# Temporal bottleneck with Strassen-Winograd products: the sums T3 and T1 computed on GpSimd instead of VectorE

## The chip, the cores and the metric

The kernel runs on one core of a Trainium2 chip. The metric is the device time of one execution in microseconds (us), as the median of several runs. Engines are named as the profile names them: PE is TensorE (its matmuls), PEld its weight loads, DVE is VectorE, ACT is ScalarE, POOL is GpSimd, SP is SyncE, which issues the DMAs of x and of the output.

## What is computed

`x` has the shape (128, 1024, 14, 14): 16 clips of T = 8 frames, 1024 channels, 14x14 positions. Cut to what matters, with the four depthwise convolutions over time written as they are:

```python
y = einsum('nchw,oc->nohw', x, w1) + b1                  # 1024 -> 512 channels
z = y with the 8 frames of a clip as the last axis
out = dwconv_t(z, wb1, bb1) + dwconv_t(z, wb2, bb2) \
    + dwconv_t(z, wb3, bb3) + dwconv_t(z, wb4, bb4)      # 1, 3, 5 and 7 taps over the frames
out = einsum('nihw,oi->nohw', out, w2) + b2              # 512 -> 1024 channels
return x + out
```

All inputs and the output are float32.

## The kernel before

**Tiling.** The 16 x 196 positions are cut into 49 units of 64 positions. A unit is 512 columns (8 frames x 64 positions). Channels lie on the 128 partitions: x has KB = 8 blocks of them, the hidden layer MB = 4. Four units of x lie in a ring in SBUF (`xs`); SP loads unit u + 4 into the slot of unit u once u's results, which are added into `xs` in place, are stored (`load` and `store`, L205 and L212).

**Precision.** Each float32 operand of a matmul is split in two: ACT writes the rounded high part (`q_hi`, L356 for operands of the first layer, L426 for those of the second), DVE the remainder (`q_lo`, L529 and L595). A product is then three matmuls (high x high, high x low, low x high). The pair `q_hi`, `q_lo` has two buffers, which alternate with each operand that PE takes.

**Two units together.** Unit 0 is handled alone. The other 48 go in 24 pairs (a, b), loop index p. For a pair the first layer is a 2x2 block product (rows: halves of the hidden channels; columns: the units a and b; the inner index: halves of the input channels), computed by the Strassen-Winograd scheme with seven products in place of eight. B11 and B21 are the two channel halves of unit a, B12 and B22 those of unit b. Its sums of x are

- T3 = B22 - B12 (needs only x),
- T2 = T3 + B11 (`S2_T2`, builds on T3),
- T4 = T2 - B21 (`A22_T4`, builds on T2),
- T1 = B12 - B11 (needs only x).

Each sum is made in two halves, h = 0 and h = 1, of 128 partitions x 1024 elements, into the same two places in turn: `yd[D21]` for h = 0 and `yd[Y_C]` for h = 1 (`T_AT`). So T2 may overwrite T3 only when T3 has been split, and T3 of the next pair may be written into `yd[D21]` only when the convolution result that lay there has been taken, and into `yd[Y_C]` only when the side taps of D12, which read it, are done.

**Order.** There is no scheduler: every engine has its instruction list written by hand, and semaphores tie them. On PE one pair is: A11_B11, A12_B21, then the second layer of the unit a of the pair before (`conv2`), S3_T3, `conv2` of the unit b of the pair before, S2_T2, A22_T4, S1_T1, S4_B22. A product is 24 matmuls, a `conv2` 96; the second half of a product's operand (h = 1) is waited for ahead of the seventh matmul.

**VectorE.** Beside the `q_lo` splits DVE computes the sums (`sum_t`, L539 to L556), adds product results to the hidden values (`add_y`, L562), applies the six taps beside the centre one (`side`, L589; each reads a hidden tile and its own output tile), splits them (`split_d`, L595), and adds the second layer's result and bias into x (`add_out`, L601). `sum_t` raises `t_ready`, on which ACT's split of the sum waits; DVE's split waits for ACT's.

The part of DVE's list ahead of the product S3_T3, for a pair that isn't the first, is: two `split_x`, side taps, four `split_d`, the side taps of D22 (8 instructions, then 4 behind the first `add_out`), `add_y11` twice, `sum_t(S3_T3, 0)`, side taps of D12, `split_t(S3_T3, 0)`, the last four side instructions of D12, `sum_t(S3_T3, 1)`, one `add_out`, `split_t(S3_T3, 1)`. The sums of T1 stand directly behind the splits of T4 (L762, L763), and the splits of T1 directly behind them.

**GpSimd.** It sums the taps and biases once at the start (L258 to L265) and does nothing after that.

Of the kernel before, what the change touches and what calls it, by code (L numbers as in the profile page):

```python
# [8 lines left out]
def bottleneck_kernel(nc, x, w1, w2, small, small_sizes, out):  # L9
    f32, f32r = mybir.dt.float32, mybir.dt.float32r  # L10
    ALU, ACT = mybir.AluOpType, mybir.ActivationFunctionType
# [6 lines left out]
    KB = C // P  # L18
    MB = HID // P
# [4 lines left out]
    RING = 4  # L24
# [3 lines left out]
    PAIRS = (UNITS - 1) // 2  # L28
    KH, MH = KB // 2, MB // 2
    PRODUCTS = 7  # L30
    A11_B11, A12_B21, S3_T3, S2_T2, A22_T4, S1_T1, S4_B22 = range(PRODUCTS)
# [3 lines left out]
    SIDES = 2 * len(SIDE_TAPS)  # L35
# [4 lines left out]
    def pieces(u):  # L40

        found, at, end = [], u * SPAN, (u + 1) * SPAN
        while at < end:
            n = min(end - at, HW - at % HW)
            found.append((at // HW, at % HW, n, at - u * SPAN))
            at += n
        return found

    def moved(u):

        return sum(2 * len(pieces(v)) for v in range(u % RING, u + 1, RING))
# [19 lines left out]
    def b_of(p, i):  # L71

        return 3 + PRODUCTS * p + i
# [5 lines left out]
    with ctx:  # L79
        def sb(name, shape, dt=f32):  # L80
            return ctx.enter_context(nc.sbuf_tensor(name, shape, dt))

        def sem(name):
            return ctx.enter_context(nc.semaphore(name))
# [13 lines left out]
        yd = sb("yd", [P, 7, MH, COLS])  # L98
        D11, D21, D22, D12, Y_A, Y_B, Y_C = range(7)
        T_AT = (D21, Y_C)  # L100
# [32 lines left out]
        x_loaded = [[sem(f"x_loaded{r}_{j}") for j in range(KB // 2)] for r in range(RING)]  # L133
# [8 lines left out]
        t_ready = sem("t_ready")  # L142
        b_hi_ready = sem("b_hi_ready")
        b_lo_ready = sem("b_lo_ready")
# [7 lines left out]
        sides_done = [sem(f"sides_done{q}") for q in range(4)]  # L152
        d_hi_ready = sem("d_hi_ready")
        d_lo_ready = sem("d_lo_ready")
# [7 lines left out]
        def turn(q, p):  # L162

            return p + 1 if q in (D11, D21) else p
# [7 lines left out]
        def x_of(u, k0, k1):  # L172
            return xs[:, u % RING, k0:k1, :, :].rearrange("p k t s -> p k (t s)")

        def x_half(u, kh, h):
            return x_of(u, KH * kh + 2 * h, KH * kh + 2 * h + 2)
# [4 lines left out]
        def a(p):  # L181
            return 2 * p + 1

        def b(p):
            return 2 * p + 2
# [65 lines left out]
        @block.gpsimd  # L251
        def _(pool):
            pool.wait_ge(params_loaded, 16)
            n = 0
            for t in (kernels[2], kernels[1], kernels[0]):
                reach = t.shape[2] // 2
                mid = taps[:, :, MID - reach:MID + reach + 1]
                nc.gpsimd.tensor_tensor(mid, mid, t, ALU.add).then_inc(pool_step, 1)  # L258
                n += 1
                pool.wait_ge(pool_step, n)  # L260
            nc.gpsimd.tensor_tensor(bias[:, :], at['bb1'], at['bb2'], ALU.add).then_inc(pool_step, 1)
            pool.wait_ge(pool_step, n + 1)
            nc.gpsimd.tensor_tensor(bias[:, :], bias[:, :], at['bb3'], ALU.add).then_inc(pool_step, 1)
            pool.wait_ge(pool_step, n + 2)
            nc.gpsimd.tensor_tensor(bias[:, :], bias[:, :], at['bb4'], ALU.add).then_inc(params_ready, 1)  # L265

        @block.tensor
        def _(pe):
# [251 lines left out]
        def _(dve):  # L520
# [18 lines left out]
            def sum_t(p, i, h):  # L539

                b11, b21 = x_half(a(p), 0, h), x_half(a(p), 1, h)
                b12, b22 = x_half(b(p), 0, h), x_half(b(p), 1, h)
                t = yd[:, T_AT[h], :, :]
                if i == S3_T3:
                    dve.wait_ge(x_loaded[b(p) % RING][h], 16 * moved(b(p)))
                    dve.wait_ge(x_loaded[b(p) % RING][KB // 4 + h], 16 * moved(b(p)))

                    if h == 0:
                        dve.wait_ge(d_lo_ready, MB * (a(p - 1) + 1 if p > 0 else 1))
                    elif p > 0:  # L550
                        dve.wait_ge(sides_done[D12], SIDES * turn(D12, p))
                else:
                    dve.wait_ge(b_lo_ready, 2 * (b_of(p, i) - 1) + h + 1)
                left, right, op = {S3_T3: (b22, b12, ALU.subtract), S2_T2: (t, b11, ALU.add),
                                   A22_T4: (t, b21, ALU.subtract), S1_T1: (b12, b11, ALU.subtract)}[i]
                nc.vector.tensor_tensor(t, left, right, op).then_inc(t_ready, 1)  # L556

            def add_y(p, y, c, i, bank, begun, done):
# [5 lines left out]
            def add_y11(p, c):  # L564
                add_y(p, Y_A, c, A12_B21, w_ps, y11_begun, y11_done)
# [87 lines left out]
            for p in range(PAIRS):  # L653
# [21 lines left out]
                if not first:  # L675
                    side(p - 1, D22, 2)
                    side(p - 1, D22, 3)
                    add_out(ua, 0)
                    side(p - 1, D22, 4)
                    side(p - 1, D22, 5)  # L680
                    add_out(ua, 1)
                    side(p - 1, D12, 0)
                    side(p - 1, D12, 1)
                    add_out(ua, 2)
                    add_y11(p, 0)
                    add_y11(p, 1)
                    sum_t(p, S3_T3, 0)
                    add_out(ua, 3)
                    side(p - 1, D12, 2)
                    side(p - 1, D12, 3)  # L690
                    add_out(ua, 4)
                    split_t(p, S3_T3, 0)
                    side(p - 1, D12, 4)
                    side(p - 1, D12, 5)
                    sum_t(p, S3_T3, 1)
                    add_out(ua, 5)
                    split_t(p, S3_T3, 1)
                    add_out(ua, 6)
                else:
                    split_w2(1)  # L700
                    add_y11(p, 0)
                    add_y11(p, 1)
                    add_out(ua, 0)

                    nc.vector.tensor_tensor(S3, A11, A21, ALU.subtract).then_inc(s_ready[3], 1)
                    nc.vector.tensor_tensor(S2, S1, A11, ALU.subtract).then_inc(s_ready[2], 1)
                    add_out(ua, 1)
                    sum_t(p, S3_T3, 0)
                    sum_t(p, S3_T3, 1)
                    dve.wait_ge(s_ready[2], 1)  # L710
                    nc.vector.tensor_tensor(S4, A12, S2, ALU.subtract).then_inc(s_ready[4], 1)
                    add_out(ua, 2)
                    split_t(p, S3_T3, 0)
                    split_t(p, S3_T3, 1)
                    add_out(ua, 3)
                    split_sum(S3_T3, S3)
                    split_sum(S2_T2, S2)
                    add_out(ua, 4)
                    add_out(ua, 5)
# [39 lines left out]

                split_t(p, A22_T4, 0)  # L760
                split_t(p, A22_T4, 1)
                sum_t(p, S1_T1, 0)  # L762
                sum_t(p, S1_T1, 1)  # L763

                split_t(p, S1_T1, 0)
                split_t(p, S1_T1, 1)
# [15 lines left out]
            p = PAIRS - 1  # L782
# [69 lines left out]
```

## Time and profile before

| what | value |
|---|---|
| median of 3 runs | 2034.69 us (2033.84 to 2036.0) |
| the profiled execution: device time | 2034.9 us |
| its span in the trace | 2032.9 us |
| PE busy | 2008.6 us, 99% |
| DVE busy | 1766.1 us, 87% |
| ACT busy | 738.7 us, 36% |
| POOL busy | 1.9 us, 10 instructions |
| DMA | 211.33 MB, mean 104 GB/s |

The page gives busy time by engine, then the span in slices, the queues, the chain of work that ended last, and groups of instructions with the idle time before them. In a timeline a row can stand for several instructions of one kind in a row (x6): its second number is then the time from the first one's start to the last one's end. Consecutive DVE instructions overlap by some 0.07 to 0.1 us, and consecutive matmuls overlap as well, so for them the distance from start to start is what counts. A busy share alone does not say what an engine waits for: that is read from the timeline around the wait.

### The profile page before, as it was taken

The numbers are of one execution on the slowest core, as the hardware profiler recorded it, in microseconds if no ns is written. First come the engines' busy times: TensorE is split into PE (matmuls) and PEld (weight loads), VectorE is DVE, ScalarE is ACT, GpSimd is POOL, SyncE is SP. The second block draws the span as 40 slices with busy tenths as digits, with TensorE's granted clock in tenths as the row PEclk, the third lists the DMA queues.
The fourth block names the chain that finished last, engine by engine and source line by source line (L and its number), as shares of the span: only waits on it lengthen the run. The fifth ranks groups of instructions, "written<-read, shape, count | busy, mean of one in ns | idle before, by whom it ended". The sixth has DMA issues, their size and how long they took to land.

```text
span 2032.9 us, 23439 instructions
## 1 busy us (share of the span) xinstructions
PE 2008.6 (99%) x8832; PEld 1657.5 (82%) x8832; DVE 1766.1 (87%) x2507; ACT 738.7 (36%) x942; POOL 1.9 (0%) x10
## 2 busy tenths in 40 slices
PE   7999999999999999999999999999999999999998
PEld 5788888888888888888888888888888888888877
DVE  7998898988988989889889898898888988988985
ACT  5434244243343442433424324334244243342430
POOL 0000000000000000000000000000000000000000
PEclk9999999999999999999999999999999999999999
DMA  9588959789498895999989998979969689497874
GB/s 208 68 134 95 110 92 113 119 79 132 78 108 122 72 135 89 98 127 63 122 99 100 133 78 104 100 104 113 105 92 98 129 88 114 90 115 115 77 57 83
DMA packets 1068417, 211.33 MB, mean 104 GB/s; under 512 B 1065232, under 2 KB 1067280, under 8 KB 1068304
## 3 DMA queue, kind: packets, MB, share of 16 engines
q1 hardware_dynamic: 1068160, 209.78, 91.0%
q8 instruction: 70, 1.15, 0.3%
q14 instruction: 43, 0.35, 0.1%
q10 hardware_dynamic: 144, 0.05, 0.0%
HBM read 107.00 MB, written 102.76 MB: 103 GB/s over the span
## 4 chain that ended last, share of the span: by engine, by line
PE 95%; DVE 3%; SPq 1%; issue 0%; DMA 0%; ACT 0%; ACTq 0%; DVEq 0%
PE o_ps L301 17%; PE o_ps L303 17%; PE o_ps L302 17%; PE w_ps L284 8%; PE w_ps L286 8%; PE w_ps L285 8%; PE z_ps L284 6%; PE z_ps L286 6%; PE z_ps L285 6%; DVE yd L589 1%; DVE q_lo L529 1%; DVE xs L601 0%; DMA xs<-w_dram 0%; SPq L205 0%; DVE wc_lo L606 0%
## 5 line engine op out<-in xcount | busy, mean ns | idle before, releaser
L589 DVE SCALAR_TENSOR_TENSOR yd<-yd,params 128x448 f32<-128x448 f32 (+2 forms) x1176 | 647.4, 609 | 0.0
L301 PE MATMUL o_ps<-q_hi,w_hi 128*128 128x512 f32 x1568 | 610.1, 389 | 3.1 <-DVE q_lo L595 3.1
L303 PE MATMUL o_ps<-q_hi,w_lo 128*128 128x512 f32 x1568 | 610.0, 389 | 0.0
L302 PE MATMUL o_ps<-q_lo,w_hi 128*128 128x512 f32 x1568 | 610.0, 389 | 0.0
L356 ACT ACTIVATE q_hi<-yd 128x1024 fp32r<-128x1024 f32 x194 | 202.9, 1058 | 610.8 <-DVE yd L556 354.8
L601 DVE SCALAR_TENSOR_TENSOR xs<-o_ps,params,xs 128x512 f32<-128x512 f32 x392 | 291.8, 745 | 119.9 <-PE o_ps L303 119.9
L301 PEld LDWEIGHTS o_ps<-q_hi,w_hi 128*128 128x128 f32 x1568 | 294.3, 188 | 64.8 <-issue 2.0
L303 PEld LDWEIGHTS o_ps<-q_hi,w_lo 128*128 128x128 f32 x1568 | 294.4, 188 | 61.1
L302 PEld LDWEIGHTS o_ps<-q_lo,w_hi 128*128 128x128 f32 x1568 | 294.3, 188 | 61.0
L284 PE MATMUL w_ps<-q_hi,wc_hi 128*128 128x512 f32 x784 | 307.8, 393 | 11.9 <-DVE q_lo L529 11.9
L286 PE MATMUL w_ps<-q_hi,wc_lo 128*128 128x512 f32 x784 | 306.3, 391 | 0.0
L285 PE MATMUL w_ps<-q_lo,wc_hi 128*128 128x512 f32 x784 | 306.1, 390 | 0.0
L529 DVE TENSOR_TENSOR q_lo<-yd,q_hi 128x1024 fp32r<-128x1024 f32 x194 | 234.5, 1220 | 45.7 <-ACT q_hi L356 45.7
L529 DVE TENSOR_TENSOR q_lo<-xs,q_hi 128x1024 fp32r<-128x1024 f32 x148 | 180.4, 1220 | 88.0 <-ACT q_hi L356 88.0
L284 PE MATMUL z_ps<-q_hi,wc_hi 128*128 128x512 f32 x592 | 230.5, 389 | 4.1 <-ACT yd L369 2.7
L285 PE MATMUL z_ps<-q_lo,wc_hi 128*128 128x512 f32 x592 | 230.3, 389 | 0.0
L286 PE MATMUL z_ps<-q_hi,wc_lo 128*128 128x512 f32 x592 | 230.3, 389 | 0.0
L356 ACT ACTIVATE q_hi<-xs 128x1024 fp32r<-128x1024 f32 x148 | 148.9, 1052 | 112.5 <-PE w_ps L286 63.5
L284 PEld LDWEIGHTS w_ps<-q_hi,wc_hi 128*128 128x128 f32 x784 | 147.9, 189 | 47.5 <-DVE q_lo L529 14.8
L402 ACT ACTIVATE yd<-yd,bias,params 128x512 f32<-128x512 f32 x196 | 153.3, 808 | 84.9 <-DVE yd L562 84.9
L286 PEld LDWEIGHTS w_ps<-q_hi,wc_lo 128*128 128x128 f32 x784 | 147.8, 188 | 31.3
L285 PEld LDWEIGHTS w_ps<-q_lo,wc_hi 128*128 128x128 f32 x784 | 148.0, 189 | 30.0
(37 smaller groups left out, 1091.4 us busy)
## 6 DMA issues: line engine op xcount, KB each, us to landing
xs<-x_dram SPq DMA_DIRECT2D x272, 256.0 KB, 5.2
out_dram<-xs SPq DMA_DIRECT2D x272, 256.0 KB, 5.7
xs<-x_dram SPq DMA_DIRECT2D x16, 240.0 KB, 4.0
out_dram<-xs SPq DMA_DIRECT2D x16, 240.0 KB, 7.4
xs<-x_dram SPq DMA_DIRECT2D x16, 224.0 KB, 4.0
out_dram<-xs SPq DMA_DIRECT2D x16, 224.0 KB, 8.0
xs<-x_dram SPq DMA_DIRECT2D x16, 208.0 KB, 3.8
out_dram<-xs SPq DMA_DIRECT2D x16, 208.0 KB, 7.9
```

The costliest lines, as they stand in the source:

```text
L284: nc.tensor.matmul(o, hi, qh, start=(k == 0 and starts), stop=False, skip_group_check=adds)
L285: nc.tensor.matmul(o, hi, ql, start=False, stop=False, skip_group_check=adds)
L286: last = nc.tensor.matmul(o, lo, qh, start=False, stop=(k == KH - 1), skip_group_check=adds)
L301: nc.tensor.matmul(o, hi, q_hi[:, n % 2, j, :], start=(j == 0), stop=False)
L302: nc.tensor.matmul(o, hi, q_lo[:, n % 2, j, :], start=False, stop=False)
L303: last = nc.tensor.matmul(o, lo, q_hi[:, n % 2, j, :], start=False, stop=(j == MB - 1))
L356: nc.scalar.activation(q_hi[:, n % 2, half(h), :], raw, ACT.Copy).then_inc(b_hi_ready, 1)
L402: nc.scalar.activation(yd[:, q, c, :], yd[:, Y_OF[q], c, :], ACT.Identity, bias=bias[:, m:m + 1], scale=taps[:, m, MID:MID + 1]).then_inc( ...
L529: nc.vector.tensor_tensor(q_lo[:, n % 2, half(h), :], raw, q_hi[:, n % 2, half(h), :].bitcast(f32), ALU.subtract).then_inc(b_lo_ready, 1)
L589: nc.vector.scalar_tensor_tensor(d, yd[:, Y_OF[q], c, of], taps[:, m, tap:tap + 1], d, ALU.mult, ALU.add).then_inc(sides_done[q], 1)
L601: nc.vector.scalar_tensor_tensor(xk, o_ps[k % OB][:, 0:COLS], b2_t[:, k:k + 1], xk, ALU.add, ALU.add).then_inc(o_read, 1)
```

## The change

The two halves of T3 and the two halves of T1 of every pair are no longer instructions of VectorE but of GpSimd, in a loop over the pairs behind the sums of taps and biases. T2 and T4, which build on T3, stay on VectorE. The places, the operands and the semaphore `t_ready` are the same. GpSimd takes over the waits: for T3 the loads of unit b, and for h = 0 the splits of the unit a before (`d_lo_ready`) and, newly written out, the second split of T1 of the pair before; for h = 1 the side taps of D12. For T1 it waits for the split of T4 of the same half. On VectorE the instructions behind the removed ones move up, with no other reordering. No DMA, buffer or matmul is changed.

```diff
--- before.py
+++ after.py
@@ -264,6 +264,29 @@
             pool.wait_ge(pool_step, n + 2)
             nc.gpsimd.tensor_tensor(bias[:, :], bias[:, :], at['bb4'], ALU.add).then_inc(params_ready, 1)
 
+            def sum_x(p, i, h):
+
+                if i == S3_T3:
+                    pool.wait_ge(x_loaded[b(p) % RING][h], 16 * moved(b(p)))
+                    pool.wait_ge(x_loaded[b(p) % RING][KB // 4 + h], 16 * moved(b(p)))
+
+                    if h == 0:
+                        pool.wait_ge(d_lo_ready, MB * (a(p - 1) + 1 if p > 0 else 1))
+                        if p > 0:
+                            pool.wait_ge(b_lo_ready, 2 * b_of(p - 1, S1_T1) + 2)
+                    elif p > 0:
+                        pool.wait_ge(sides_done[D12], SIDES * turn(D12, p))
+                    left, right = x_half(b(p), 1, h), x_half(b(p), 0, h)
+                else:
+                    pool.wait_ge(b_lo_ready, 2 * b_of(p, A22_T4) + h + 1)
+                    left, right = x_half(b(p), 0, h), x_half(a(p), 0, h)
+                nc.gpsimd.tensor_tensor(yd[:, T_AT[h], :, :], left, right, ALU.subtract).then_inc(t_ready, 1)
+
+            for p in range(PAIRS):
+                for i in (S3_T3, S1_T1):
+                    for h in range(2):
+                        sum_x(p, i, h)
+
         @block.tensor
         def _(pe):
             def product(i, n, g, banks, free=None, freed=0, starts=True, first=False):
@@ -539,20 +562,9 @@
             def sum_t(p, i, h):
 
                 b11, b21 = x_half(a(p), 0, h), x_half(a(p), 1, h)
-                b12, b22 = x_half(b(p), 0, h), x_half(b(p), 1, h)
                 t = yd[:, T_AT[h], :, :]
-                if i == S3_T3:
-                    dve.wait_ge(x_loaded[b(p) % RING][h], 16 * moved(b(p)))
-                    dve.wait_ge(x_loaded[b(p) % RING][KB // 4 + h], 16 * moved(b(p)))
-
-                    if h == 0:
-                        dve.wait_ge(d_lo_ready, MB * (a(p - 1) + 1 if p > 0 else 1))
-                    elif p > 0:
-                        dve.wait_ge(sides_done[D12], SIDES * turn(D12, p))
-                else:
-                    dve.wait_ge(b_lo_ready, 2 * (b_of(p, i) - 1) + h + 1)
-                left, right, op = {S3_T3: (b22, b12, ALU.subtract), S2_T2: (t, b11, ALU.add),
-                                   A22_T4: (t, b21, ALU.subtract), S1_T1: (b12, b11, ALU.subtract)}[i]
+                dve.wait_ge(b_lo_ready, 2 * (b_of(p, i) - 1) + h + 1)
+                left, right, op = {S2_T2: (t, b11, ALU.add), A22_T4: (t, b21, ALU.subtract)}[i]
                 nc.vector.tensor_tensor(t, left, right, op).then_inc(t_ready, 1)
 
             def add_y(p, y, c, i, bank, begun, done):
@@ -684,7 +696,6 @@
                     add_out(ua, 2)
                     add_y11(p, 0)
                     add_y11(p, 1)
-                    sum_t(p, S3_T3, 0)
                     add_out(ua, 3)
                     side(p - 1, D12, 2)
                     side(p - 1, D12, 3)
@@ -692,7 +703,6 @@
                     split_t(p, S3_T3, 0)
                     side(p - 1, D12, 4)
                     side(p - 1, D12, 5)
-                    sum_t(p, S3_T3, 1)
                     add_out(ua, 5)
                     split_t(p, S3_T3, 1)
                     add_out(ua, 6)
@@ -705,8 +715,6 @@
                     nc.vector.tensor_tensor(S3, A11, A21, ALU.subtract).then_inc(s_ready[3], 1)
                     nc.vector.tensor_tensor(S2, S1, A11, ALU.subtract).then_inc(s_ready[2], 1)
                     add_out(ua, 1)
-                    sum_t(p, S3_T3, 0)
-                    sum_t(p, S3_T3, 1)
                     dve.wait_ge(s_ready[2], 1)
                     nc.vector.tensor_tensor(S4, A12, S2, ALU.subtract).then_inc(s_ready[4], 1)
                     add_out(ua, 2)
@@ -759,8 +767,6 @@
 
                 split_t(p, A22_T4, 0)
                 split_t(p, A22_T4, 1)
-                sum_t(p, S1_T1, 0)
-                sum_t(p, S1_T1, 1)
 
                 split_t(p, S1_T1, 0)
                 split_t(p, S1_T1, 1)
```

## Rows read from the trace of the kernel before

**Rows 1.** Page, busy time by engine

```profile
PE 2008.6 (99%) x8832; PEld 1657.5 (82%) x8832; DVE 1766.1 (87%) x2507; ACT 738.7 (36%) x942; POOL 1.9 (0%) x10
```

**Rows 2.** Waits of PE, whole span: who waited for whom, us, times, longest

```profile
PE w_ps L284 <- DVE q_lo L529: 11.9, 4, 8.9
PE o_ps L301 <- DVE q_lo L595: 3.1, 2, 1.6
```

**Rows 3.** Timeline, a pair's stretch ahead of S3_T3: start, length, engine, line, operation, [idle before]

```profile
1001.80 1.22 DVE L529 TENSOR_TENSOR q_lo<-xs,q_hi 128x1024 fp32r<-128x1024 f32 x1 [0.69 <-ACT q_hi L356]
...
1011.06 4.58 DVE L589 SCALAR_TENSOR_TENSOR yd<-yd,params 128x448 f32<-128x448 f32 x8
1015.56 0.74 DVE L601 SCALAR_TENSOR_TENSOR xs<-o_ps,params,xs 128x512 f32<-128x512 f32 x1
1016.22 1.92 DVE L589 SCALAR_TENSOR_TENSOR yd<-yd,params 128x320 f32<-128x320 f32 x4
...
1022.98 1.20 DVE L556 TENSOR_TENSOR yd<-xs 128x1024 f32<-128x1024 f32 x1
1024.11 0.73 DVE L601 SCALAR_TENSOR_TENSOR xs<-o_ps,params,xs 128x512 f32<-128x512 f32 x1
```

**Rows 4.** Timeline, the end of that stretch, DVE, ACT and PE

```profile
1028.68 1.92 DVE L589 SCALAR_TENSOR_TENSOR yd<-yd,params 128x320 f32<-128x320 f32 x4
1030.74 1.22 DVE L556 TENSOR_TENSOR yd<-xs 128x1024 f32<-128x1024 f32 x1
...
1031.99 1.06 ACT L356 ACTIVATE q_hi<-yd 128x1024 fp32r<-128x1024 f32 x1 [6.72 <-DVE yd L556]
...
1033.09 1.23 DVE L529 TENSOR_TENSOR q_lo<-yd,q_hi 128x1024 fp32r<-128x1024 f32 x1 [0.47 <-ACT q_hi L356]
...
1034.45 0.42 PE L284 MATMUL w_ps<-q_hi,wc_hi 128*128 128x512 f32 x1
...
1034.71 0.39 PE L285 MATMUL w_ps<-q_lo,wc_hi 128*128 128x512 f32 x1
```

**Rows 5.** Groups by line and form, DVE: shapes, count, busy us, mean ns of one

```profile
L589 DVE SCALAR_TENSOR_TENSOR yd<-yd,params 128x448 f32<-128x448 f32 x392 | 243.4, 676 | 0.0
...
L589 DVE SCALAR_TENSOR_TENSOR yd<-yd,params 128x320 f32<-128x320 f32 x392 | 192.8, 542 | 0.0
...
L556 DVE TENSOR_TENSOR yd<-xs 128x1024 f32<-128x1024 f32 x96 | 114.9, 1218 | 3.1
```

**Rows 6.** Groups by line and form, POOL, the same columns

```profile
L258 POOL TENSOR_TENSOR params<-params 128x20 f32<-128x20 f32 x1 | 0.2, 224 | 2.9 <-DMA params<-small_dram 2.9
...
L258 POOL TENSOR_TENSOR params<-params 128x4 f32<-128x4 f32 x1 | 0.2, 203 | 0.1
```

**Rows 7.** Timeline, 4 to 6 us, POOL and DVE

```profile
4.70 0.69 DVE L523 TENSOR_TENSOR wc_lo<-xs,wc_hi 128x512 fp32r<-128x512 f32 x1 [4.70 <-ACT wc_hi L341]
4.77 0.68 POOL L265 TENSOR_TENSOR bias<-bias,params 128x4 f32<-128x4 f32 x1
```

**Rows 8.** Busy time in two stretches; last: granted clock, DMA share, GB/s

```profile
84.00:88.00 4.00, 3.79 (x10) 3.06 (x11) 4.00 (x5) 1.64 (x3) 0.00 (x0) 0.58 0.99 134
...
1003.00:1012.00 9.00, 9.00 (x41) 7.45 (x40) 9.00 (x17) 3.55 (x6) 0.00 (x0) 1.00 0.00 0
```

**Rows 9.** Timeline, the splits of T4 and the sums of T1 in that pair

```profile
1061.70 2.36 DVE L529 TENSOR_TENSOR q_lo<-yd,q_hi 128x1024 fp32r<-128x1024 f32 x2 [0.40 <-ACT q_hi L356]
...
1067.58 1.05 ACT L356 ACTIVATE q_hi<-yd 128x1024 fp32r<-128x1024 f32 x1
...
1071.23 0.39 PE L284 MATMUL z_ps<-q_hi,wc_hi 128*128 128x512 f32 x1
```

**Rows 10.** Timeline, the first pair: DVE, and PE at the start of its product A22_T4

```profile
49.43 2.28 DVE L612 TENSOR_TENSOR w_lo<-w_raw,w_hi 128x2048 fp32r<-128x2048 f32 x1
...
53.49 1.21 DVE L705 TENSOR_TENSOR xs<-xs 128x1024 f32<-128x1024 f32 x1
...
84.21 0.77 PE L284 MATMUL w_ps<-q_hi,wc_hi 128*128 128x512 f32 x1 [2.42 <-DVE q_lo L529]
```

## Prediction

> **What bounds the kernel now.** I read four views, in this order. The page's busy times come first [rows 1]: PE has 99% of the span, DVE 87%. That says PE is the bound as long as it is fed, and that DVE is close behind. The second view is what PE waited for [rows 2]: 11.9 us in four waits for a split of DVE, one of them the 8.9 us until its first matmul, and 3.1 us in two waits near the end. So hardly any PE idle time is there to be won. The third view is the timeline of one pair, of which there are 24, and here the reader is to see how tight the feeding is [rows 3, 4]. In full flow the starts of two matmuls lie 0.227 us apart, a pair has 7 x 24 + 2 x 96 = 360 of them, so 81.6 us. DVE runs without a gap from 1001.80 to the end of the split at 1033.09 + 1.23 = 1034.32, except for the 0.47 us in which it waits for ACT. PE's seventh matmul of S3_T3 stands at 1034.45, and it is the one that needs that split. Its distance to the next is 0.26 in place of 0.227 [rows 4]: PE was held by some 0.03 us. So the chain of DVE from the first split of the pair to the second half of T3 ends exactly when PE asks for it. It has no slack at all, although DVE has idle time elsewhere. Whatever lengthens this stretch stalls PE, in 23 pairs (the first pair has its own order). Whatever shortens it gains next to nothing.
>
> **What is removed.** Four sums per pair, 96 in all, 1.218 us each [rows 5], but 1.13 us each in DVE's flow (1022.98 to 1024.11) [rows 3]. That is 24 x 4 x 1.13 = 108 us of DVE's work, nearly all of it beside PE's. Two places count. In the first pair DVE is behind, and PE waits for the split of T4: it stands still 2.4 us [rows 10]. From 84.21, behind that stop, it runs slowly for a while: the granted clock is 0.58 in the mean over 84 to 88 us, so mostly at the lower of its two levels (1.2 and 2.4 GHz), and 0.42 x 3.8 us = 1.6 us more are lost [rows 8]. Both T3 sums lie ahead of this on DVE, so 2.27 us could go, and the slow stretch with them: at most 3.9 us. In the other pairs at most the 0.03 to 0.04 us per pair can go, 1 us in all. The largest gain is then 5 us, 0.24%. This is the ceiling, whatever GpSimd does.
>
> **What one sum costs on GpSimd (D).** The trace shows only its tiny ones: 203 ns for 4 columns, 224 ns for 20 [rows 6]. By their slope 1024 columns take 0.20 + 1020 x 0.0013 = 1.5 us, the lower end. Yet so short an operation may hide its slope. The streaming rate of a known engine is DVE's, (676 - 542)/128 = 1.05 ns per column [rows 5]. If GpSimd's two inputs came one behind the other at that rate, D = 0.20 + 2 x 1024 x 0.00105 = 2.35 us; with the output in turn as well it would be 3.4 us, the upper end. I take 2.35, since the row below speaks for a narrow way into memory. GPSIMD Engine Reference, a page of the Trainium skill, states in its section 3.1 (elementwise, side-by-side cycle accounting) 4497 ns for an addition of 2048 float32 columns; half of it is 2.25 us by that page's figure, an estimate that would put the sum 4 us lower than mine. No row here has an operation of that size.
>
> **What the two engines cost each other (X).** One row is telling [rows 7]. The last bias sum on GpSimd has 4 columns and took 0.68 us. It started 0.07 us behind a DVE operation with two inputs in SBUF (4.70, 0.69 long) and ended at 5.45, just after DVE's end at 5.39. The five others of GpSimd, of 4 to 20 columns and with DVE idle, took 0.20 to 0.22 [rows 6]. I read this as an access that one engine holds for the length of an instruction while the other waits. If it holds both ways, DVE will wait up to D for a sum that got in first. The Trainium skill's page SBUF — State Buffer says so, in "Who interferes with whom": a VectorE instruction with two SBUF inputs contends with a GpSimd one that reads SBUF, and the later one waits for the whole of the earlier. The row bears out the half in which GpSimd is the one that waits; without the other half the sum would be that of the first rival below.
>
> **T3, h = 0.** Its waits end at 1011.06 with the last `split_d`: x of unit b is there, as the DMA share from 1003 on is zero [rows 8], and T1 of the pair before is long split. At 1011.06 DVE has eight side taps in a row, each with two inputs in SBUF, then `add_out` at 1015.56, which reads one input from PSUM, then side taps again at 1016.22 [rows 3]. Either GpSimd gets in between two side taps and DVE stands for X = D = 2.35, or it gets in only at `add_out`, and then the side taps behind it wait 2.35 - 0.66 = 1.69. The trace does not say which; I take the middle, 2.0. The sum itself is wanted only at 1024, so its own lateness costs nothing. DVE has saved 1.13 and lost 2.0.
>
> **T3, h = 1.** It has to wait for the last side taps of D12, as before: they ended at 1028.68 + 1.92 = 1030.60. After the change they end at 1030.60 - 1.13 + X. Then follow 0.14 us to the start (as now, to 1030.74), D, about 0.1 to ACT, 1.06 on ACT, 0.05, and 1.23 on DVE [rows 4]: the split ends at 1032.05 + X + D. Beside it DVE has only `add_out`, which I take as free of the conflict. PE isn't held up to 1034.35. With D = 2.35 PE is late by X + 0.05, so by 1.74 to 2.40 us, the middle 2.07, in each of 23 pairs: 23 x 2.07 = 47.6 us (40 to 55). What is behind the split in DVE's and in PE's queue moves by the same amount, and DVE's idle time later in the pair takes up the rest, so the delay isn't paid twice. Now it is covered by nothing: this is the place with zero slack.
>
> **T1.** Cost nothing. Its first half can start when the first split of T4 is done, and at the latest behind both, at 1061.70 + 2.36 = 1064.06 [rows 9]. Two sums end by 1068.8. ACT took the second half at 1067.58 before, now at 1068.9; DVE, held by the second sum until 1068.8, then does two splits, to about 1071.2. PE starts the product at 1071.23 and needs the second half only six matmuls later, 1072.6. The first half is ready at 1070.0. The cover is 1.2 us; it would be gone from D = 2.9 us on, and at the upper end of 3.4 us this adds about 1 us per pair.
>
> **First pair.** GpSimd can start at 49.5, but DVE is in a split of two SBUF inputs until 51.7 [rows 10]. With the hold, the first half runs from 51.7 to 54.1 and keeps DVE's next such instruction (53.49) waiting 0.6 us; the second costs 1.7 to 2.4. Together 2.3 to 3.0 against 2.27 saved: 0, with -0.1 and +0.8 as ends.
>
> **Sum.** The profiled execution took 2034.9 us (span 2032.9), 0.2 us above the median of the runs, so no correction is needed. 2034.9 + 47.6 + 0 = 2082.5; I say 2082, and 2074 to 2092 for this case by its own ends (40 and 56, and 1 us of spread).
>
> **The rivals.** (1) *DVE is not held.* X = 0, everything else as above. For it: no row shows DVE waiting for GpSimd, and one row of GpSimd is little. Against it: whatever made a 4-column sum last as long as DVE's instruction is exclusive, and nothing says that one side has right of way. Then the split ends at 1034.40, PE is late by about 0.1 us per pair (+1.4 over now, with 23 pairs), and the first pair gives back up to 3.8: 2034.9 + 1.4 - 3.8 = 2032.5, within 0.2%. This is the case on the other side. The point from which a loss begins is one sum: PE is late as soon as X + D is over 1034.35 - 1032.05 = 2.3 us. (2) *A quick sum, no hold.* D = 1.5, X = 0: chain early by 0.8, all stalls gone, 2034.9 - 3.8 - 0.9 = 2030.2, faster by 0.23%. (3) *A quick or partial hold.* D = 1.5 with the hold: X = 0.84 to 1.5, PE late by 0.04 to 0.7 per pair, 1 to 16 us; or D = 2.35 with DVE held for a part of it, X = 0.5 to 1, late by 0.55 to 1.05, 13 to 24 us: 2036 to 2059. (4) *More than the likeliest.* D = 3.4: X = 2.74 to 3.4, PE late by 3.8 to 4.5 (1032.05 + X + 3.4 - 1034.35), 88 to 103 us, and 23 from T1: 2123 to 2161. Or each stall of 2 us brings a slow stretch behind it, as at 84.21: 23 x 1.6 = 37 more, 2119. Against this: at 1980 PE also waits for DVE, up to 1.6 us [rows 2], without a slow stretch that the page's granted clock would show.
>
> **How the numbers follow.** Likeliest case 0.55; rival 1, 0.14; rival 2, 0.05; rival 3, 0.12; rival 4, 0.14. For 8 in 10 I take 2032 to 2100: it leaves out rival 2 and rival 4, 0.19 together, and takes in the rest. It is wide to the left because of one condition for which the trace holds only half of the proof. A measurement of this kernel can tell about 0.2%, 4 us, from no change. Faster by more than that is rival 2 alone, 0.05; within it are rival 1 and the lowest part of rival 3, 0.16; slower is the rest, 0.79.
>
> **What would show it.** The profile after should have 96 sums of 128x1024 on POOL, some 2.3 us apart where two follow each other. DVE's side taps at the start of the stretch should show one of them lengthened, or a gap, by 1.7 to 2.4 us, once per pair. PE should have one wait per pair, at the seventh matmul of S3_T3, for the split of DVE at L529, 23 or 24 times and near 2 us. If DVE's groups keep their means and PE has no such wait, rival 1 holds. If PE waits at S1_T1 as well, the cover of T1 was too thin. If the stalls are there but the sums on GpSimd take 3 us or more, D was the wrong term, not X. If the row at 84.21 loses its wait, the first pair gained what I have put at nothing. The forecast is wrong if the single long row of GpSimd had another cause than DVE, or if DVE takes precedence whenever both ask.

## Result and profile after

The changed kernel takes 2116.38 us (median of 4 runs, 2114.93 to 2118.08) against 2034.26 us before in the same comparison: ratio 1.0401, 95% interval 1.0385 to 1.0416. It is 82 us slower. The prediction was 2082 with 2032 to 2100, so the direction was right and the size was too small.

The page of the changed kernel, busy time by engine and one group of its part 5; they answer to [rows 1] and to the last row of [rows 5]:

```profile
span 2112.9 us, 23462 instructions
PE 2044.5 (97%) x8832; PEld 1679.1 (79%) x8832; DVE 1735.9 (82%) x2411; ACT 737.0 (35%) x942; POOL 261.1 (12%) x106
L283 POOL TENSOR_TENSOR yd<-xs 128x1024 f32<-128x1024 f32 x96 | 259.2, 2709 | 1783.5 <-DVE q_lo L552 771.7
```

VectorE was to lose 24 x 4 x 1.218 = 117 us of busy time, and has lost only 30. Most of what takes up the difference can be seen in the groups by line and form of the changed kernel (mean ns of one behind the busy time):

```profile
L601 DVE SCALAR_TENSOR_TENSOR yd<-yd,params 128x448 f32<-128x448 f32 x392 | 291.0, 800 | 0.0
L552 DVE TENSOR_TENSOR q_lo<-yd,q_hi 128x1024 fp32r<-128x1024 f32 x194 | 261.1, 1358 | 161.7 <-ACT q_hi L379 160.5
L601 DVE SCALAR_TENSOR_TENSOR yd<-yd,params 128x384 f32<-128x384 f32 x392 | 217.7, 613 | 0.0
L601 DVE SCALAR_TENSOR_TENSOR yd<-yd,params 128x320 f32<-128x320 f32 x392 | 195.2, 552 | 0.0
```

The side taps of 448 columns were 676 ns in [rows 5] and are 800 ns in the mean, 47.6 us more in all. The splits of the sums were 1220 ns and are 1358, 26.6 us more. Side taps of 384 columns, of which 388 of 392 meet no sum on GpSimd, are nearly as they were: 613 ns, 609 before.

The timeline of the changed kernel at the first half of T3, the place of [rows 3] (start, length, engine, line, operation):

```profile
1048.20 6.73 DVE L601 SCALAR_TENSOR_TENSOR yd<-yd,params 128x448 f32<-128x448 f32 x8
1048.52 2.62 POOL L283 TENSOR_TENSOR yd<-xs 128x1024 f32<-128x1024 f32 x1 [24.35 <-DVE q_lo L607]
1054.86 0.74 DVE L613 SCALAR_TENSOR_TENSOR xs<-o_ps,params,xs 128x512 f32<-128x512 f32 x1
```

Eight side taps took 4.58 us and take 6.73: VectorE is held for X = 2.15 us. GpSimd's record begins at 1048.52, in the middle of a side tap, and ends before the `add_out` at 1054.86: it came in between two side taps. It is 2.62 us long where the sum takes 2.40 without a side tap beside it (below); I read the 0.22 as its wait for the side tap that was running.

The timeline at the second half of T3, the place of [rows 4]:

```profile
1066.83 1.94 DVE L601 SCALAR_TENSOR_TENSOR yd<-yd,params 128x320 f32<-128x320 f32 x4
...
1068.93 2.40 POOL L283 TENSOR_TENSOR yd<-xs 128x1024 f32<-128x1024 f32 x1 [17.79 <-DVE yd L601]
...
1071.36 1.06 ACT L379 ACTIVATE q_hi<-yd 128x1024 fp32r<-128x1024 f32 x1 [7.10 <-POOL yd L283]
...
1071.38 0.39 PE L309 MATMUL w_ps<-q_hi,wc_lo 128*128 128x512 f32 x1
...
1072.45 1.23 DVE L552 TENSOR_TENSOR q_lo<-yd,q_hi 128x1024 fp32r<-128x1024 f32 x1 [3.03 <-ACT q_hi L379]
...
1073.73 0.60 PE L307 MATMUL w_ps<-q_hi,wc_hi 128*128 128x512 f32 x1 [1.97 <-DVE q_lo L552]
...
1074.13 0.63 PE L308 MATMUL w_ps<-q_lo,wc_hi 128*128 128x512 f32 x1
...
1074.56 0.63 PE L309 MATMUL w_ps<-q_hi,wc_lo 128*128 128x512 f32 x1
...
1074.98 0.63 PE L307 MATMUL w_ps<-q_hi,wc_hi 128*128 128x512 f32 x1
```

The sum takes D = 2.40 us. The chain sum, ACT, VectorE ends at 1073.68, and PE's seventh matmul stands at 1073.73, which is 2.35 us behind the sixth where 0.227 is normal: 2.12 us lost. What follows is a second loss. From 1073.73 the matmuls start 0.40 to 0.43 us apart, not 0.227, until 1077.48. The busy time by stretches of the changed kernel (the last three numbers are granted clock, DMA share and GB/s) shows why:

```profile
1000.00:1070.00 70.00, 70.00 (x310) 57.97 (x309) 58.72 (x82) 24.38 (x31) 9.36 (x4) 1.00 0.72 105
...
1074.00:1078.00 4.00, 4.00 (x12) 3.10 (x12) 4.00 (x8) 0.50 (x1) 0.00 (x0) 0.57 0.29 66
```

The granted clock is 1.00 before the stall and 0.57 in the mean over the four microseconds behind it, mostly the lower of the two levels (1.2 of 2.4 GHz).

In what follows the late matmul is this seventh one of S3_T3, and a slow stretch is such a run of matmuls at the lower clock. Read off the matmul starts of the whole changed kernel, the 23 pairs behind the first have a stall of this kind each: 48.7 us together. Behind 19 of them comes a slow stretch, and what is lost within 8 us behind the 23 stalls is 32.9 us together. The first pair lost 0.3 us (3.12 us from matmul start to matmul start at 84.64, where it was 2.81 at 84.21). The sum is 48.7 + 32.9 + 0.3 = 81.9 us. In the two traces PE's last matmul starts 81.3 us later than before (2108.65 and 2027.32) and the span is 80.0 us longer; the medians differ by 82.1. The waits of PE over the whole span, which answer to [rows 2]:

```profile
PE w_ps L307 <- DVE q_lo L552: 57.2, 27, 8.9
PE o_ps L324 <- DVE q_lo L607: 3.1, 2, 1.6
```

They went from 11.9 us in 4 to 57.2 us in 27: 45 us more. A reader who took that for the loss would miss the slow stretches, as in them PE is busy.

### The profile page after: what moved, and what is told of

Its sections match the earlier page's. It is cut to its first block, busy times and chain, and to the rows that moved or that the text cites. A ratio compares the mean times of both kernels' runs of the same rounds, so it can differ in the third digit from the quotient of the medians.

```text
span 2112.9 us, 23462 instructions
## 1 busy us (share of the span) xinstructions
PE 2044.5 (97%) x8832; PEld 1679.1 (79%) x8832; DVE 1735.9 (82%) x2411; ACT 737.0 (35%) x942; POOL 261.1 (12%) x106
## 4 chain that ended last, share of the span: by engine, by line
PE 56%; DVE 35%; POOL 3%; ACT 3%; issue 2%; SPq 1%; DMA 0%; POOLq 0%; DVEq 0%; ACTq 0%
DVE yd L601 21%; PE o_ps L324 9%; PE o_ps L326 9%; PE o_ps L325 9%; PE w_ps L307 6%; PE w_ps L308 6%; PE w_ps L309 6%; DVE q_lo L552 4%; PE z_ps L307 4%; PE z_ps L309 4%; PE z_ps L308 4%; DVE xs L613 4%; DVE q_lo L607 3%; POOL yd L283 3%; ACT q_hi L379 2%
## 5 line engine op out<-in xcount | busy, mean ns | idle before, releaser
L601 DVE SCALAR_TENSOR_TENSOR yd<-yd,params 128x448 f32<-128x448 f32 (+2 forms) x1176 | 697.5, 655 | 0.0
L283 POOL TENSOR_TENSOR yd<-xs 128x1024 f32<-128x1024 f32 x96 | 259.2, 2709 | 1783.5 <-DVE q_lo L552 771.7
L552 DVE TENSOR_TENSOR q_lo<-yd,q_hi 128x1024 fp32r<-128x1024 f32 x194 | 261.1, 1358 | 161.7 <-ACT q_hi L379 160.5
L307 PE MATMUL w_ps<-q_hi,wc_hi 128*128 128x512 f32 x784 | 321.7, 410 | 57.2 <-DVE q_lo L552 57.2
L308 PE MATMUL w_ps<-q_lo,wc_hi 128*128 128x512 f32 x784 | 318.6, 406 | 0.0
L309 PE MATMUL w_ps<-q_hi,wc_lo 128*128 128x512 f32 x784 | 318.0, 406 | 0.0
L307 PEld LDWEIGHTS w_ps<-q_hi,wc_hi 128*128 128x128 f32 x784 | 155.2, 198 | 101.2 <-DVE q_lo L552 65.3
L309 PEld LDWEIGHTS w_ps<-q_hi,wc_lo 128*128 128x128 f32 x784 | 155.3, 198 | 34.0
L396 ACT ACTIVATE yd<-z_ps,params 128x512 f32<-128x512 f32 x144 | 95.1, 678 | 247.5 <-DVE yd L601 236.9
```

Source lines behind the costliest of these rows:

```text
L283: nc.gpsimd.tensor_tensor(yd[:, T_AT[h], :, :], left, right, ALU.subtract).then_inc(t_ready, 1)
L307: nc.tensor.matmul(o, hi, qh, start=(k == 0 and starts), stop=False, skip_group_check=adds)
L308: nc.tensor.matmul(o, hi, ql, start=False, stop=False, skip_group_check=adds)
L309: last = nc.tensor.matmul(o, lo, qh, start=False, stop=(k == KH - 1), skip_group_check=adds)
L552: nc.vector.tensor_tensor(q_lo[:, n % 2, half(h), :], raw, q_hi[:, n % 2, half(h), :].bitcast(f32), ALU.subtract).then_inc(b_lo_ready, 1)
L601: nc.vector.scalar_tensor_tensor(d, yd[:, Y_OF[q], c, of], taps[:, m, tap:tap + 1], d, ALU.mult, ALU.add).then_inc(sides_done[q], 1)
```

## Experiments

The theory to be tested: nothing but the stretch ahead of S3_T3 matters; in it VectorE is held by the first half of T3 (X), the second half is longer on GpSimd (D), and the stalls of PE that follow bring slow stretches. The rivals: any sum on GpSimd costs; only one of X and D counts; GpSimd's activity, not the stall, lowers the clock.

### Each sum alone

**T1 alone on GpSimd.** Against the kernel before:

```diff
-                sum_t(p, S1_T1, 0)
-                sum_t(p, S1_T1, 1)
...
+            for p in range(PAIRS):
+                for h in range(2):
+                    pool.wait_ge(b_lo_ready, 2 * b_of(p, A22_T4) + h + 1)
+                    nc.gpsimd.tensor_tensor(yd[:, T_AT[h], :, :], x_half(b(p), 0, h), x_half(a(p), 0, h),
+                                            ALU.subtract).then_inc(t_ready, 1)
```

> The kernel before with the two T1 sums alone on GpSimd. Theory (the whole loss sits in the stretch ahead of S3_T3, where DVE has no slack; T1 has a cover of 1.2 us): no wait of PE at S1_T1, 2033 to 2037 us. Rival (any sum on GpSimd costs, wherever it stands, because DVE is held by it): the second split of T1 is held as well and PE waits some 1 us in 24 pairs, 2055 us or more.

Measured: 2035.44 us (before 2034.67), ratio 1.0004, interval 0.9995 to 1.0013. No difference that can be told. VectorE is held here as well; its split of the sums, by line and form:

```profile
L535 DVE TENSOR_TENSOR q_lo<-yd,q_hi 128x1024 fp32r<-128x1024 f32 x194 | 260.9, 1357 | 102.5 <-ACT q_hi L362 101.2
```

The changed kernel has 1358 ns there. The 26.6 us of holds at T1 are real and cost nothing, since there is cover. The first rival falls.

**First half of T3 alone on GpSimd, in 23 pairs.** Against the kernel before:

```diff
+            for p in range(1, PAIRS):
+                pool.wait_ge(x_loaded[b(p) % RING][0], 16 * moved(b(p)))
+                pool.wait_ge(x_loaded[b(p) % RING][KB // 4], 16 * moved(b(p)))
+                pool.wait_ge(d_lo_ready, MB * (a(p - 1) + 1))
+                pool.wait_ge(b_lo_ready, 2 * b_of(p - 1, S1_T1) + 2)
+                nc.gpsimd.tensor_tensor(yd[:, T_AT[0], :, :], x_half(b(p), 1, 0), x_half(b(p), 0, 0),
+                                        ALU.subtract).then_inc(t_ready, 1)
...
-                    sum_t(p, S3_T3, 0)
                     add_out(ua, 3)
```

> The kernel before with only the first half of T3 on GpSimd, in the 23 pairs behind the first. Theory (DVE's side taps are held once per pair for 2.15 us, and 1.13 us of DVE's work is gone): PE stalls 1.0 us per pair, so 2034 + 23 = 2057 us, and up to 2090 if the granted clock falls behind each stall for some 4 us (1.4 us lost each). Rival (the loss is the late second half, the hold is hidden): DVE's chain is 1.13 us shorter, 2033 us.

Measured: 2055.27 us (before 2034.67), ratio 1.0102, interval 1.0085 to 1.0119. The 448-column side taps are at 779 ns. The late matmul is 1.22 us behind the matmul before it in 19 pairs, so 1.0 us is lost each, as VectorE's 2.15 - 1.13; in the other four the distance is 0.57 us or less. The mean granted clock is 0.999: there are no slow stretches.

**Second half of T3 alone on GpSimd, in 23 pairs.** Against the kernel before:

```diff
+            for p in range(1, PAIRS):
+                pool.wait_ge(x_loaded[b(p) % RING][1], 16 * moved(b(p)))
+                pool.wait_ge(x_loaded[b(p) % RING][KB // 4 + 1], 16 * moved(b(p)))
+                pool.wait_ge(sides_done[D12], SIDES * turn(D12, p))
+                pool.wait_ge(t_ready, 2 + 8 * p + 1)
+                nc.gpsimd.tensor_tensor(yd[:, T_AT[1], :, :], x_half(b(p), 1, 1), x_half(b(p), 0, 1),
+                                        ALU.subtract).then_inc(t_ready, 1)
...
-                    sum_t(p, S3_T3, 1)
                     add_out(ua, 5)
```

> The kernel before with only the second half of T3 on GpSimd, in the 23 pairs behind the first. Theory (nothing is held, but a sum of 2.40 us stands where one of 1.22 stood, in a chain without slack): PE stalls 1.15 us per pair, 2034 + 27 = 2061 us, up to 2093 if the clock falls behind each stall. Rival (the hold of DVE is all there is to the loss): 2035 us.

Measured: 2063.43 us (before 2034.67), ratio 1.0142, interval 1.0127 to 1.0157. From its timeline:

```profile
1042.76 1.94 DVE L597 SCALAR_TENSOR_TENSOR yd<-yd,params 128x320 f32<-128x320 f32 x4
1044.62 0.75 DVE L609 SCALAR_TENSOR_TENSOR xs<-o_ps,params,xs 128x512 f32<-128x512 f32 x1
1044.94 2.39 POOL L272 TENSOR_TENSOR yd<-xs 128x1024 f32<-128x1024 f32 x1 [80.57 <-DVE yd L597]
```

The sum lasts 2.39 us; the `add_out` beside it, with one input from SBUF, keeps its 0.75. So here D alone is at work, and PE loses 1.41 - 0.23 = 1.18 us per pair, and 0.1 more until its starts are 0.227 apart again. The two halves together make 20.6 + 28.8 = 49.4 us, about the 48.7 of the stalls in the changed kernel. They add up as far as the stalls go, and leave out the 33 us of the slow stretches, which neither half has by itself.

### Is it the hold, and of what

**One wait more in the changed kernel.**

```diff
                         if p > 0:
                             pool.wait_ge(b_lo_ready, 2 * b_of(p - 1, S1_T1) + 2)
+                            pool.wait_ge(sides_done[D12], SIDES * (p - 1) + 2 * MH)
```

> The changed kernel with one wait more: GpSimd starts the first half of T3 only when the first two side taps of D12 are done, so that it runs beside DVE's add_out, add_y11 twice and add_out, which read at most one input from SBUF, 2.5 us in a row. Theory (the loss is DVE held at its two-input side taps, plus the longer second half): the hold goes, the side taps keep 4.6 us for eight, the split of the second half ends at 32.05 + 0 + 2.40 against 34.35 allowed, 0.1 us late per pair: 2036 to 2039 us. Rival (GpSimd's latency alone, or its activity, is what costs): little is won back, above 2090 us.

Measured: 2037.05 us, ratio to before 1.0011, interval 1.0001 to 1.002. One wait, which only makes GpSimd start later, gives back 79 of the 82 us. Its timeline shows the sum beside four VectorE instructions that it doesn't hold:

```profile
1022.71 0.73 DVE L614 SCALAR_TENSOR_TENSOR xs<-o_ps,params,xs 128x512 f32<-128x512 f32 x1
1022.95 2.41 POOL L284 TENSOR_TENSOR yd<-xs 128x1024 f32<-128x1024 f32 x1 [34.34 <-DVE yd L602]
1023.37 1.27 DVE L575 TENSOR_TENSOR yd<-w_ps,yd 128x512 f32<-128x512 f32 x2
...
1024.56 0.73 DVE L614 SCALAR_TENSOR_TENSOR xs<-o_ps,params,xs 128x512 f32<-128x512 f32 x1
1025.22 2.19 DVE L602 SCALAR_TENSOR_TENSOR yd<-yd,params 128x384 f32<-128x384 f32 x4
```

**A redundant operation on GpSimd.** The kernel before, with VectorE's sums all in place, and in 23 pairs one operation on GpSimd into the same tile, at the place of the first half of T3, three times with another operation. GpSimd's waits are those of the changed kernel, and VectorE waits for the operation's end ahead of its own `sum_t(p, S3_T3, 0)`; the lines that differ:

```diff
+                nc.gpsimd.tensor_tensor(yd[:, T_AT[0], :, :], x_half(b(p), 1, 0), x_half(b(p), 0, 0), ALU.subtract)
+                nc.gpsimd.tensor_copy(yd[:, T_AT[0], :, :], x_half(b(p), 1, 0))
+                nc.gpsimd.memset(yd[:, T_AT[0], :, :], 0.0)
```

> The kernel before, all sums on VectorE as they were, plus the first half of T3 computed once more on GpSimd at the place where the changed kernel has it (23 pairs), into the same tile ahead of VectorE's own. It measures the hold alone. Theory: DVE's side taps are held 2.15 us per pair with nothing saved, PE stalls 2.15 us per pair as in the changed kernel, 2034.7 + 49 = 2084, and with the clock falls of the changed kernel (some 1.4 us in the mean) up to 2116. Rival (no hold): 2035.

> The same kernel with a copy on GpSimd (one input of 1024 columns) in place of the sum. Theory (held for the length of any GpSimd instruction that reads SBUF): a copy lasts some 1.2 us if it reads at one column per clock, so DVE is held about 1.0 us and PE stalls 1.0 us in 23 pairs, 2058 us. Rival (only two inputs against two inputs collide): 2035 us.

> The same kernel with a memset of the same tile on GpSimd (it writes 1024 columns and reads none) in place of the sum. Theory (what is shared is the way by which GpSimd reads SBUF and DVE its second input): no hold, 2035 us. Rival (GpSimd's writes or its mere activity hold DVE too): over 2045 us.

Measured, beside 2033.96 us for the kernel before: the subtraction 2111.75 us (ratio 1.0383, 1.0365 to 1.04), the copy 2049.61 (1.0075, 1.006 to 1.009), the memset 2032.86 (0.9994, 0.9984 to 1.0003). The subtraction costs 78 us, nearly the changed kernel's 82, with nothing saved and VectorE's own sums in place: the held side taps are enough for stalls and slow stretches. The copy costs a stall of 0.93 - 0.23 = 0.7 us per pair, less than the 1.0 that I expected, at a mean clock of 0.999. Its timeline:

```profile
193.70 5.37 DVE L597 SCALAR_TENSOR_TENSOR yd<-yd,params 128x448 f32<-128x448 f32 x8
194.00 1.29 POOL L273 COPY yd<-xs 128x1024 f32<-128x1024 f32 x1 [74.08 <-DVE q_lo L603]
```

The eight side taps take 5.37 us in place of 4.58, so the copy holds them for 0.79. That is its record of 1.29 us less 0.50, as the subtraction's 2.15 is 2.62 less 0.47: the beginning of either record lies beside the side tap that was running, and the next side tap is held until the GpSimd operation ends. The memset costs nothing. Here is its timeline:

```profile
1010.05 4.58 DVE L597 SCALAR_TENSOR_TENSOR yd<-yd,params 128x448 f32<-128x448 f32 x8
...
1010.34 0.96 POOL L273 MEMSET yd<- 128x1024 f32 x1 [80.69 <-DVE q_lo L603]
```

The same eight side taps keep their 4.58 us though GpSimd writes 1024 columns beside them. So what holds VectorE is GpSimd's reading of SBUF, met by an instruction with two SBUF inputs. SBUF — State Buffer, a page of the Trainium skill, says in "Who interferes with whom" that a VectorE instruction with two SBUF inputs contends with a GpSimd instruction that reads SBUF, not with one that only writes it, and that outside VectorE's 2-port modes one with at most one SBUF input does not contend. The 4.58 us beside the memset, the 6.73 beside the sum and the 0.75 of `add_out` beside a sum bear out these three.

### What lowers the clock

The changed kernel and the redundant subtraction had slow stretches, the two single halves had none. Either GpSimd's sum brings them or the length of PE's stall does. The first experiment has no GpSimd in it: redundant subtractions on VectorE ahead of `sum_t(p, S3_T3, 0)`, in 23 pairs, each with a wait for its own end.

```diff
+                    nc.vector.tensor_tensor(yd[:, T_AT[0], :, :], x_half(b(p), 1, 0), x_half(b(p), 0, 0), ALU.subtract)
+                    nc.vector.tensor_tensor(yd[:, T_AT[0], :, :][:, 0:1, :], x_half(b(p), 1, 0)[:, 0:1, :],
+                                            x_half(b(p), 0, 0)[:, 0:1, :], ALU.subtract)
                     sum_t(p, S3_T3, 0)
```

> The kernel before with two redundant VectorE subtractions (1024 and 512 columns) ahead of the first half of T3 in 23 pairs, and nothing on GpSimd: DVE's chain is longer by 1.13 + 0.60 + 2 x 0.14 = 2.0 us. It tells why the changed kernel lost more than its stalls. Theory (a PE stall of some 2 us is enough to bring the slow stretch behind it): PE waits 2.0 us per pair, 46 us, and most stalls are followed by a granted clock near 0.6 for 4 us, so 2105 to 2115. Rival (GpSimd's activity lowers the clock, or something else in the changed kernel): stalls alone, 2081 us with the clock at 1.00.

Measured: 2080.75 us (before 2033.96), ratio 1.0227, interval 1.0212 to 1.0243, mean granted clock 0.999. My theory as I had written it fell here: stalls of 2.0 us did not bring a single slow stretch. The distances of the late matmul to the one before it were 2.12 to 2.14 us in this kernel (one of 2.48), 2.27 to 2.29 with the redundant subtraction on GpSimd, 2.35 or 2.36 in most pairs of the changed kernel. That left both causes open, and two kernels were made to part them: a longer stall without GpSimd (768 columns in place of 512 in the second subtraction, `[:, :, 0:384]` for `[:, 0:1, :]`), and a shorter one with it (480 of the 512 columns in each of the two blocks of the redundant subtraction on GpSimd).

> extra_dve_2 with 768 columns in place of 512 in its second redundant subtraction, so a stall 0.27 us longer: 2.40 us from matmul start to matmul start, where the run before had 2.13 and no slow stretch, and the changed kernel 2.36 with slow stretches. Nothing on GpSimd. Theory A (the length of PE's stall decides): slow stretches now appear without GpSimd, 2081 + 6 + 30 = 2117 us. Theory B (the GpSimd sum inside VectorE's side taps brings them): clock stays at 1.00, 2087 us.

> extra_pool_read2 with 960 of the 1024 columns in the redundant sum on GpSimd, about 0.14 us shorter, so PE's stall falls from 2.28 to about 2.14 us from start to start, as in extra_dve_2. Theory A (the length of the stall decides): the slow stretches go or become few, about 2082 us. Theory B (GpSimd's sum brings them): they stay, about 2108 us.

Measured, beside 2033.9 us: the longer stall without GpSimd 2117.92 us (ratio 1.0414, 1.04 to 1.0429), mean clock 0.983; the shorter one with GpSimd 2083.26 us (1.024, 1.0225 to 1.0254). Its four executions differ: 2078.00, 2080.75, 2085.76 and 2085.82 us, at mean clocks of 0.999, 0.998, 0.996 and 0.995. The trace is of the first of these. Busy time in the stretch behind a stall, first of the kernel with the longer stall, then of the one with GpSimd's 960 columns:

```profile
1077.50:1081.50 4.00, 4.00 (x12) 3.09 (x12) 4.00 (x8) 0.50 (x1) 0.00 (x0) 0.58 0.33 76
```

```profile
1057.00:1061.00 4.00, 4.00 (x18) 3.31 (x19) 4.00 (x7) 0.69 (x2) 0.00 (x0) 1.00 0.37 83
```

| kernel | late matmul behind the one before it, us | pairs with a slow stretch | stalls, us | lost behind them, us |
|---|---|---|---|---|
| two subtractions on VectorE, 512 | 2.12 to 2.14 | 0 of 23 | 44.1 | 2.5 |
| 960 columns on GpSimd | 2.14 or 2.15 | 0 of 23 | 43.5 | 2.5 |
| 1024 columns on GpSimd | 2.27 to 2.29 | 18 of 23 | 47.0 | 31.3 |
| the changed kernel | 2.35 or 2.36 | 19 of 23 | 48.7 | 32.9 |
| two subtractions on VectorE, 768 | 2.39 or 2.40 | 20 of 23 | 50.2 | 34.5 |

Each row is one traced execution. The second column has the value of at least 21 of the 23 pairs, the last what is lost within 8 us behind the stalls, of which 0.1 us each is the first matmul's slower start. The order is that of the stall, whoever makes it: from the second row to the third the distance grows by 0.13 us and the loss behind the stalls by 29 us. The second row is its kernel's quickest execution. In the changed kernel 19 slow stretches brought the mean clock from 0.999 to 0.984, 0.0008 each; by that, an estimate, the execution at 0.995 had about five. So the fall becomes rare with the shorter stall and does not quite go. GpSimd isn't needed for it, as the last row shows, and the shorter stall takes most of it away with GpSimd still at work; a small part of GpSimd's own isn't excluded, as the four executions of the first row all lay at 0.998 or 0.999.

### Two kernels that may gain

**Four `add_out` of the first pair later**, in the kernel before, for the 3.9 us that the prediction named as this pair's ceiling:

```diff
-                    add_out(ua, 4)
-                    add_out(ua, 5)
...
-                    add_out(ua, 6)
...
-                    add_out(ua, 7)
...
                 split_t(p, S1_T1, 1)
+                if first:
+                    for k in range(4, KB):
+                        add_out(ua, k)
```

> The kernel before, nothing on GpSimd, with four of the first pair's add_out (4 to 7) moved behind the splits of T1. It takes the ceiling put on the first pair: DVE reaches the split of T4 2.6 us earlier, the wait of 2.4 us and the slow stretch behind it (1.6 us) go: 2034.3 - 3.9 = 2030.4 us, ratio 0.998. Rival (another operand is late next, or the stores of unit 0 that come later delay a load): 2032 to 2035 us.

Measured: 2033.21 us (before 2033.9), ratio 0.9995, interval 0.9986 to 1.0004: no gain that can be told. In its matmul starts the first pair's distance of 2.81 us is down to 0.82 and the slow stretch behind it is gone, but a new distance of 1.04 us stands at 134.29, at the seventh matmul of S3_T3 of the second pair. With the first pair earlier, the next chain without slack was late. The clean fall of 3.9 us was a wrong expectation.

**The same, and the first half of T3 on GpSimd with the gate**, in 23 pairs; the second half and T1 stay on VectorE, where `sum_t(p, S3_T3, 0)` is gone and `sum_t(p, S3_T3, 1)` waits for GpSimd's half. On GpSimd, behind the other waits of this sum:

```diff
+                pool.wait_ge(sides_done[D12], SIDES * (p - 1) + 2 * MH)
+                nc.gpsimd.tensor_tensor(yd[:, T_AT[0], :, :], x_half(b(p), 1, 0), x_half(b(p), 0, 0),
+                                        ALU.subtract).then_inc(t_ready, 1)
```

> first_pair_reordered with the first half of T3 on GpSimd in 23 pairs, started only behind the second side tap of D12, so that it runs beside DVE instructions with at most one SBUF input. Second half and T1 stay on VectorE. Theory: DVE's chain becomes 1.1 us shorter than PE allows, the 0.03 us holds per pair go, 2030.4 - 0.8 = 2029.6 us. Rival (the sum is still caught by side taps at its end): 2031 us or more.

Measured: 2028.57 us (11 runs, 2028.38 to 2030.72; before 2033.9), ratio 0.9977, interval 0.9968 to 0.9986. It is the fastest of all, 0.23% below the kernel before. Its waits of PE over the whole span:

```profile
PE w_ps L293 <- DVE q_lo L538: 9.5, 3, 8.8
PE o_ps L310 <- DVE q_lo L605: 3.1, 2, 1.6
```

No pair behind the first has a late matmul any more: the chain ahead of S3_T3 is shorter by the sum and held by nothing.

## Why the prediction missed

- **What bounds the kernel**: right. The chain ahead of S3_T3 has next to no slack, and all but 0.3 us of what was lost was lost there.
- **D**: put at 2.35 us, measured 2.40 (2.39 in the kernel with the second half alone). That came from supposing that the two inputs are read one behind the other at VectorE's rate; the number fits, and how GpSimd reads them no run shows. The lower end of 1.5 from the slope of the tiny operations was far off: the short operations here did not tell the rate of the long one.
- **X**: put at 2.0 as the middle of 1.69 and 2.35, measured 2.15. Of the two ways that it left open, GpSimd gets in behind the side tap that is running; of the two readings of the one long row [rows 7], that both sides are held was right, and the first rival (VectorE is not held) falls with the redundant subtraction.
- **The stalls of PE**: put at 47.6 us in 23 pairs, measured 48.7. A part of that closeness is luck: with the measured X and D its formula gives 2.25 us per pair, and most pairs lost 2.12 to 2.13. The chain has about 0.1 us of slack that was put at none; beside the redundant subtraction, too, a hold of 2.15 made a stall of 2.28 - 0.23 = 2.05 us. The single halves, +20.6 and +28.8 us, agree with X - 1.13 and with the longer sum.
- **T1 and the first pair**: put at nothing. T1 measured +0.8 us at an interval that includes no change, with VectorE's splits held as expected and covered. The first pair lost 0.3 us, inside -0.1 to +0.8. But what the prediction called the gain to be had there, up to 3.9 us, was too much: with the first pair's wait down to 0.82 us nothing could be told from no gain.
- **The step that failed** is in the fourth rival: "each stall of 2 us brings a slow stretch behind it", priced at 1.6 us each and 2119 us in all, was given a share of 0.14 together with a slow GpSimd and left out of the range. It was dismissed because the waits at the end of the kernel, up to 1.6 us, have none behind them. That was a reading from shorter waits to longer ones. In place of it the runs showed slow stretches behind 19 of 23 stalls, 32.9 us (this rival's 2119 was within 3 us of the time), and that 0.13 us of stall more or less decided on 29 us of it in two traces. The trace of before had evidence both ways: behind the 2.4 us wait at 84.21 the clock had fallen [rows 8, 10], and behind a longer one ahead of the first pair it had not (1.00 in the mean over 38 to 42 us):

```profile
37.98 0.50 PE L284 MATMUL z_ps<-q_hi,wc_hi 128*128 128x512 f32 x1 [2.73 <-ACT yd L369]
```

From matmul start to matmul start, the forecast stall of 2.07 us is 2.30 us, between the 1.95 at the end of the kernel, without a fall, and the 2.81 at 84.21, with one. The term belonged in the range at the least.

## What to carry to other kernels

In a chain with no slack, an operation moved to an engine with free time is paid by its longer duration, and by what it holds of the engine it was to relieve: here a GpSimd sum that reads SBUF stopped VectorE's next instruction with two SBUF inputs until the sum's end (2.15 us), while an instruction with PSUM as one input kept its 0.73 to 0.75 us. So place such an operation by the kind of instruction beside it; here one wait more, which starts it later, was worth 79 us. And price a regular stall of TensorE with its clock: if the trace of before has a slow stretch behind a stall of about the size that you forecast, take it into the sum or at least into the range; that another stall was not followed by one doesn't rule it out.

## What was not expected of the hardware

A small difference in the stall decides on a large loss. With 2.14 or 2.15 us between two matmul starts in 22 of 23 pairs the mean granted clock was 0.995 to 0.999, with 2.27 to 2.29 it was 0.983 or 0.984 and the kernel 28 us slower (medians 2111.75 and 2083.26 us); without GpSimd it was 0.998 or 0.999 at 2.12 to 2.14 and 0.982 or 0.983 at 2.39 or 2.40.

The length is not all that counts. Of the stalls of the larger kind 18 to 20 of 23 bring the fall, and one distance of 2.48 us in the kernel with two subtractions on VectorE (512 columns) brought none. All 14 traces of this case have the same distance of 3.12 us ahead of the first pair, at 37.7 to 38.7 us; in eight of them a slow stretch follows, in six, the kernel before and the changed one among them, it does not. What else decides stays open.
